# Bias rows of full height in the seeding matmuls, and one wait ahead of the decoder's scan

**Trace summary.** The page is one execution under the profiler, slowest core; times in us unless marked ns, Lnnn a source line. Parts: engine busy times, 40 slices in busy tenths (PEclk is TensorE's granted clock), DMA queues, the critical chain, the costliest instruction groups (busy, mean ns, idle before and its releaser), DMA issues.

```text
span 1907.6 us, 78486 instructions
## 1 busy us (share of the span) xinstructions
PE 1740.3 (91%) x25213; PEld 1403.5 (74%) x25213; DVE 1413.7 (74%) x9964; ACT 1106.9 (58%) x8726; POOL 255.0 (13%) x340
## 2 busy tenths in 40 slices
PE   5999999999999999999997888888888888888887
PEld 4888888888877777777775666666666666666665
DVE  5888888888876666666666777777777777777776
ACT  4777777777766655665554444444444444444443
POOL 3222222222000000000001111111111111111111
DMA  3111111111000000000000000000000000000000
GB/s 107 38 37 37 37 37 37 37 37 37 9 2 0 0 0 0 0 0 0 0 1 2 3 2 2 3 2 3 2 3 2 2 3 2 3 2 2 3 2 4
DMA packets 17738, 23.82 MB, mean 12 GB/s; under 512 B 12709, under 2 KB 12710, under 8 KB 17702
## 3 DMA queue, kind: packets, MB, share of 16 engines
q0 software_dynamic: 5120, 18.88, 3.5%
q1 hardware_dynamic: 12582, 4.50, 1.0%
HBM read 21.27 MB, written 2.10 MB: 12 GB/s over the span
## 4 chain that ended last, share of the span: by engine, by line
PE 34%; issue 28%; DVE 22%; ACT 8%; POOL 7%; DMA 0%; POOLq 0%; DVEq 0%; ACTq 0%
PE z_igo_b L502 10%; PE z_igo_f L502 9%; POOL ex L347 6%; ACT tcf L371 4%; DVE hhif L852 4%; PE pA L573 3%; DVE csb L847 3%; DVE csf L847 3%; ACT tcb L371 3%; PE z_f_f L502 3%; PE pB L502 3%; DVE h32b L854 2%; PE z_f_b L502 2%; DVE gfcf L841 2%; POOL rstd L345 2%
## 5 line engine op out<-in xcount | busy, mean ns | idle before, releaser
L502 PEld LDWEIGHTS z_igo_f<-hhif,hi 128*128 128x128 f16 x3072 | 242.8, 108 | 171.6 <-DVE hhif L852 135.3
L363 ACT ACTIVATE gff<-z_f_f 128x16 f32<-128x16 f32 x1024 | 187.2, 183 | 310.3 <-PE z_f_f L502 300.5
L502 PE MATMUL z_igo_f<-hhif,hi 128*128 128x16 f16 x3072 | 315.2, 183 | 50.2 <-DVE hhif L852 40.1
L502 PE MATMUL z_igo_f<-hhif,lo 128*128 128x16 f16 x3072 | 287.9, 174 | 0.0
L852 DVE SCALAR_TENSOR_TENSOR hhif<-gof,tcf 128x16 f16<-128x16 f32 x1024 | 178.5, 174 | 125.7 <-ACT tcf L371 98.1
L502 PEld LDWEIGHTS z_igo_f<-hhif,lo 128*128 128x128 f16 x3072 | 237.5, 111 | 9.4
L502 PE MATMUL z_igo_f<-hlof,hi 128*128 128x16 f16 x3072 | 233.5, 174 | 0.0
L841 DVE TENSOR_TENSOR gfcf<-gff,z_f_b 128x16 f32<-128x16 f32 x512 | 88.1, 172 | 160.2 <-ACT gff L363 153.6
L367 ACT ACTIVATE gof<-z_igo_f 128x16 f32<-128x16 f32 x1024 | 194.6, 190 | 0.0
L859 DVE TENSOR_TENSOR hlof<-h32f,hhif 128x16 f16<-128x16 f32 x1024 | 178.9, 175 | 17.4
L502 PE MATMUL z_f_f<-hlof,hi 128*128 128x16 f16 x1024 | 191.4, 187 | 0.0
(11 more groups left out here) (209 smaller groups left out, 6217.3 us busy)
## 6 DMA issues: line engine op xcount, KB each, us to landing
out_h<-yout SPq DMA_DIRECT2D x64, 32.0 KB
rows<-in_table,idx_c POOLq DMA_INDIRECT x62, 3.5
raw<-in_L_attn_Wd SPq DMA_DIRECT2D x2, 256.0 KB
raw<-in_L_attn_Uf SPq DMA_DIRECT2D x1, 256.0 KB, 2.9
raw<-in_L_attn_Ub SPq DMA_DIRECT2D x1, 256.0 KB, 4.1
raw<-in_L_attn_Wf SPq DMA_DIRECT2D x2, 128.0 KB, 5.1
raw<-in_L_attn_Wb SPq DMA_DIRECT2D x2, 128.0 KB, 5.4
raw<-in_L_attn_Ud SPq DMA_DIRECT2D x1, 256.0 KB
```

The lines of the kernel that those rows point to most:

```text
L363: a.activation(gf[d][:], z_f[d][:, k * B:(k + 1) * B], ACT.Sigmoid, scale=1 / S).then_inc(af_, 1)
L502: return nc.tensor.matmul(o, l, r, start=start, stop=True, skip_group_check=True)
```

**Timings so far.**

- median of 3 runs: 1910.31 us (1910.23 to 1910.49)
- profiled execution, its time: 1909.55 us
- its span: 1907.6 us, granted TensorE clock 1.000
- PE busy: 1740.3 us (91%)
- PEld (weight loads) busy: 1403.5 us (74%)
- DVE busy: 1413.7 us (74%)
- ACT busy: 1106.9 us (58%)
- POOL busy: 255.0 us (13%)
- chain that ended last: PE 34%, issue 28%, DVE 22%, ACT 8%, POOL 7%

**Task.**

```python
# x: (16, 512) token ids
h = einsum(emb[clip(x + [-4..4])], W) + b                 # convolution over embedding rows -> 64
a = layernorm(h)
h_fwd, h_bwd = lstm(a @ Wf + bf, Uf), lstm(a @ Wb + bb, Ub, reverse)   # last states, 128 each
z = concat(h_fwd, h_bwd) @ Wd + bd                        # the same input at every step
h = h + lstm(z, Ud, return_sequences) @ Wo + bo
h = h + moe(layernorm(h))                                 # router, top 2 of 6 experts, biases
# lstm step: z = xw + h @ U; c = sig(f)*c + sig(i)*tanh(g); h = sig(o)*tanh(c)
```

**Patch.** The tile of bias parts has 128 rows instead of 3. GpSimd clears it once, and ScalarE writes the three parts into its first three rows as before. The three kinds of matmul that use it (the seeds of the encoder's gates, the decoder's output bias, the experts' output bias) read all 128 rows, and all 128 rows of ones. In the decoder, the forget product and the tanh of the cell's gate raise one semaphore, `dready`, and the scan waits once for twice the step's number; the encoder's scan keeps its two waits.

```diff
-        bpart = sb("bpart", [PARTS, NB * P], BF16)
+        bpart = sb("bpart", [P, NB * P], BF16)
...
             nc.gpsimd.affine_select(out=ident[:], ...).then_inc(s_const, 1)
+            nc.gpsimd.memset(bpart[:], 0.0).then_inc(s_clear, 1)
             nc.gpsimd.memset(halfneg[:], -0.5).then_inc(s_const, 1)
...
                     act.wait_ge(s_row, 1)
+                    act.wait_ge(s_clear, 1)
                     for k in range(3):
-                        nc.scalar.activation(bpart[:, k * 4 * P:(k + 1) * 4 * P], b_rows[k][0:PARTS, :], ACT.Copy).then_inc(s_bpart, 1)
+                        nc.scalar.activation(bpart[0:PARTS, k * 4 * P:(k + 1) * 4 * P], b_rows[k][0:PARTS, :], ACT.Copy).then_inc(s_bpart, 1)
...
-                        act_step(0, s, dzi, dzf, daf, dai, dao, i * STEPS + s + 1)
+                        act_step(0, s, dzi, dzf, daf, dready, dao, i * STEPS + s + 1)
...
-            mm(z, bpart[:, (4 * d + r) * H:(4 * d + r + 1) * H], ones[0:PARTS, 0:SEED * B], start=r in (0, 3))
+            mm(z, bpart[:, (4 * d + r) * H:(4 * d + r + 1) * H], ones[:, 0:SEED * B], start=r in (0, 3))
...
-                            mm(pA[:, 0:D], ones[0:PARTS, :], bpart[:, BO_COL:BO_COL + D], start=True)
+                            mm(pA[:, 0:D], ones[:], bpart[:, BO_COL:BO_COL + D], start=True)
...
-                            mm(pD[:, 0:NE * D], ones[0:PARTS, :], bpart[:, E3_COL:E3_COL + NE * D], start=True)
+                            mm(pD[:, 0:NE * D], ones[:], bpart[:, E3_COL:E3_COL + NE * D], start=True)
...
             def cell(d, c_, dp_, ai_, dc_, n):
-
-                dve.wait_ge(dp_, n)
-                dve.wait_ge(ai_, n)
+                if ai_ is None:
+                    dve.wait_ge(dp_, n * 2)
+                else:
+                    dve.wait_ge(dp_, n)
+                    dve.wait_ge(ai_, n)
                 v.tensor_tensor_scan(...)
...
-                        forget(0, c_dec, daf, ddp, n)
-                        cell(0, c_dec, ddp, dai, ddc, n)
+                        forget(0, c_dec, daf, dready, n)
+                        cell(0, c_dec, dready, None, ddc, n)
```

More of the change, by code:

```diff
@@ L163, in tower @@
         s_identb = sem("s_identb")
+        s_clear = sem("s_clear")
         s_prep = sem("s_prep")
@@ L204, in tower @@
         daf = sem("daf")
-        dzi, dzf, dai, dao, dat = sem("dzi"), sem("dzf"), sem("dai"), sem("dao"), sem("dat")
-        ddp, ddc, ddhi, ddh, ddlo = sem("ddp"), sem("ddc"), sem("ddhi"), sem("ddh"), sem("ddlo")
+        dzi, dzf, dready, dao, dat = sem("dzi"), sem("dzf"), sem("dready"), sem("dao"), sem("dat")
+        ddc, ddhi, ddh, ddlo = sem("ddc"), sem("ddhi"), sem("ddh"), sem("ddlo")
         f_proj = sem("f_proj")
```

**After the run.** New time over old: 0.9642, so faster.

The kernel takes 1842.16 us (median of 4, 1840.87 to 1842.67) against 1910.39 us before on the same chip: ratio 0.9642, 95% interval 0.9625 to 0.9659, 68.2 us less. 1848 us with a range of 1828 to 1868 had been predicted.

What follows compares the result with a forecast made beforehand. TensorE was taken to pace the encoder's first stage, with a VectorE and ScalarE loop of 0.89 us just below. From 1910.3 us, minus 33, 22 and 8, plus 1 for the memset, gave 1848 us, range 1828 to 1868.

Steps and rivals of the forecast that it cites:

- The encoder's first part: Encoder stage with embedding work, paced by TensorE: half-step falls from 0.99 to about 0.915 us over 448 half-steps, 33 us.
- a floor just under it: Encoder: VectorE and ScalarE have their own loop of 0.89 us per half-step without TensorE, so the fall stops near 0.915.
- The second part of the encoder: Encoder without embedding work: scans follow each other at 0.89 us in a loop without TensorE, so it gains nothing.
- The decoder's step after the projection: Decoder: two seeds' 3-row matmuls hold up the next recurrence, 2.06 us instead of 1.69; about 0.35 x 62 chunks, 22 us.
- four changes at 0.11: Decoder, step after the projection: the two seeds' four changes of row height; removing 4 x 0.11 covers most of 0.37 us.
- The merged wait: Decoder scan: dropping the second wait returns 0.03 us in seven of eight steps, up to 13 us; 8 counted.
- The memset of the bias tile: Start of the kernel: clearing the bias tile may cost 1 us.
- The strongest way to no gain: TensorE gaps come from the remaining bf16/f16 change and the wait merges nothing: 1911 us, slower; chance of slower 0.02.

**Why the prediction was right.**

**The main cause** is the height of the bias rows. A matmul with 3 rows among matmuls with 128 held up TensorE's weight loads on entering and on leaving: the next load started 0.16 us after the 3-row one, and 0.03 us after it at full height; with the entry that is 0.22 us for each seed. With the full height alone, the waits as before, the kernel took 1845.98 us against 1909.19 on the same chip: 63.2 of the change's 68.2 us. With 64 rows the gap and the time are back (1907.80 us); with 96 rows they are gone (1837.85 us). The convolution's three neighbouring f16 products of 64 rows show the same gap at their two ends (0.22 us) and none between them, so it is the change of height and not the low height or the type. The Trainium skill, TensorEngine Tiling (Array Packing), sections Available Configurations and Key Properties, lists row modes of 128, 64 and 32 rows and says that a change of mode drains TensorE. These runs agree: 64 rows cost a gap on leaving of 0.16 us between loads and 96 rows none, 0.03 us. That the array empties in that gap no run shows.

**The encoder's first part was rightly read as paced by TensorE, with a floor just under it.** The prediction let one step of one direction (a half-step) fall from 0.99 to 0.915 us only, though 0.22 us of TensorE's time would go, because VectorE and ScalarE have a loop of 0.89 us. The half-step became 0.91 us, and the chain moved to VectorE. So 0.08 of the 0.22 us reached the end; for the rest TensorE waits for the hidden state. The gain was 37.7 us where 33 was predicted. About half of the difference is the count: the 448 half-steps of the main loop were taken, but the embedding work runs on in the two chunks behind it, and 469.8 us at 0.99 are 475 half-steps. The other half is 0.079 us for each in place of 0.075.

**The second part of the encoder was rightly left out**: 485.9 us before, 487.1 after, with 0.89 us from scan to scan in both. The gap between loads went there too, and the time did not change, so TensorE did not set the pace there.

**The decoder's step after the projection was rightly read as held up by the seeds.** It took 2.06 us and takes 1.67 now, like its neighbours, because the two bias seeds and the products from the first of them up to the recurrence take 0.96 us in place of 1.58. That is 0.62 us less, where four changes at 0.11 (0.44) had been counted; the product behind the experts' seed also starts its long weight load without the wait of 0.33 us. More than the 0.37 us that the step had lost could not come back: the recurrence now waits for its hidden state. With the full height alone the decoder is 23.7 us shorter; predicted were 22. Over all chunks of that run the step falls from a mean of 2.06 to 1.69 us, and 0.37 x 62 is 22.9 of the 23.7.

**The merged wait is worth 5.6 us by itself**, where 8 was counted (and 13 as the most). With the full height it is worth somewhat more: the decoder takes 861.2 us with the merged wait and 867.6 without it, 6.4 less, since the step after the projection then gains too. The separate wait instruction in VectorE's queue takes 21 ns, and the scan starts 0.02 us earlier without it, not 0.03. Over 512 steps 0.021 would be 10.8 us. In the chunk that was compared, with the full height and either wait, the step that stands behind GpSimd's operation of 1.65 us gains 0.01 us, two steps in the middle gain nothing, and the others 0.01 to 0.02: 0.10 us per chunk, and times 62 that is 6. What takes it back in the two middle steps wasn't followed. The merged wait's doubled count is made by a register instruction of 45 ns in VectorE's queue; that this costs nothing was not tried by itself.

**The memset of the bias tile was priced at 1 us and costs nothing that can be seen**: GpSimd clears it in 1.38 us at 6.7 us, and with the memset and 3 rows the first scan starts at 38.8 us against 38.6 before.

**The sum came out by terms that miss on both sides.** The decoder was forecast 30 us shorter and is 30.1, which is in part luck: the step after the projection gave 1.7 us more than forecast and the wait 1.6 less. The encoder's scans gave 36.5 us for 33, and the time ahead of the first scan is 1.5 us shorter, where 1 us more had been counted; seven seeds stand there, and 7 x 0.22 is 1.5.

The strongest way to no gain had been that the gaps came from the change between bf16 and f16, which stays. The gaps left with the type unchanged, so it fell.

**What to carry to other kernels.**

In a stream of full-height matmuls, look at the distance between weight loads around those of a small contraction: gaps on both sides that add up to 0.22 us cost more than the matmul itself (five of full height and 64 columns took 0.27), and rows of zeros up to 96 or 128 took them away here for one memset. Then ask what the next limit is before counting the gain: of 0.22 us per half-step only 0.08 came through, and in the stage that another loop paced, none. Two waits ahead of one instruction on a serial chain cost some 0.02 us a step here, with the gates done 0.05 us before the product; one semaphore raised by both producers saved that.

**What the runs showed that was not expected.**

That 96 rows cost what 128 cost was open before the run. The convolution's product has 64-row pieces too: in the chain of the run with the bias at 64 rows, its group with three such pieces takes 0.38 us for five matmuls where five of full height take 0.27, and the six matmuls behind it 0.26 in place of 0.15. The gaps of 0.22 us between its loads still stand in the kernel after, in one half-step of eight. Their removal wasn't tried; the chain of that part now lies on VectorE, so it may gain little.

The granted clock in the records differs between runs without a difference in time. The run with 96 rows shows 0.5 (the level of 1.2 GHz) from 36 us to the end, the kernel after shows 1.0 (2.4 GHz), and the 384-column matmul has a median of 508 ns in both (its end is modelled). Of the four runs with the full height alone, those at 1.0 took 1846.17 and 1845.79 us, those at 0.5 1847.56 and 1844.69. In these runs no difference in time goes with that record.
